# Gated cross-attention and NF4 feed-forward: K and V projected first, K's second half in one transfer, context loaded ahead of x

## The diff under test

The load order changes: context and two K blocks go first, x fourth, then K's second half as one transfer of 512 KB. The later order of pieces, chunks and scales is another too. TensorE projects K, V, Q0, Q1, Q2 in that order, with the first two scores inside Q1 and Q2. The transposes of normalised x move from the K projection into the V projection. The opening filler goes from 12 to 9 matmuls, and 4 come between the two halves of K. ScalarE's copies follow the new order, and the counts are other numbers.

```diff
-PROJECTIONS = [("k", 0), ("q", 0), ("q", 1), ("v", 0), ("q", 2)] + [...]
+PROJECTIONS = [("k", 0), ("v", 0), ("q", 0), ("q", 1), ("q", 2)] + [...]
-TURN_AT = 1
+BLOCKS_ALONE = 2
-WARM_UP, WARM_BETWEEN = 12, 6
+WARM_UP, WARM_IN_FIRST, WARM_BETWEEN = 9, 4, 6
-ACT_COUNTS = (0, 4, 0, 0, 0, 4, 0, 0, 2, 0, 2, 1, 0, 3, 3, 1, 3, 0, 1, 2, 2, 0, 3, 3,
-    1, 3, 0, 3, 3, 0, 0, 3, 2, 0, 1, 2, 2, 4, 0, 3, 0, 5, 4, 2, 4, 1, 2, 3, 2)
-DVE_COUNTS = (0, 0, 0, 2, 1, 1, 3, 2, 2, 5, 4, 4, 2, 6, 2, 8, 2, 3, 2, 1, 0, 0, 0, 4,
-    2, 0, 6, 6, 6, 4, 8)
+ACT_COUNTS = (1, 1, 0, 2, 3, 0, 0, 0, 0, 3, 0, 1, 0, 4, 5, 1, 0, 0, 4, 1, 0, 0, 4, 2, 0, 4, 0, 3, 1, 2, 0, 2, 3,
+    0, 1, 2, 1, 5, 0, 5, 5, 0, 5, 1, 6, 0, 3, 3)
+DVE_COUNTS = (0, 0, 0, 4, 0, 0, 4, 0, 8, 0, 2, 5, 7, 0, 4, 4, 2, 5, 2, 0, 5, 0, 0, 0, 2, 7, 0, 9, 4, 4)
-LOADS = "xtpcppppppscpppccppppcpcpppsppcppcppcppppcppcpppcpcpppcpppcccccscc"
+LOADS = "tbbxppcppppcpppspcppcpcppppscpppcppcppcppppcpppcppcppcppppcccsccccc"
 # SyncE
+            def load_block(e):
+                sp.dma_start(piece[0][:, e, :], weights[0][0][:, e * D:(e + 1) * D]).then_inc(block_in[e], 16)
 # ScalarE
             fill()
+            proj_copy(("k", 0))
+            fill()
             xn_copy(y_ps, slice(0, KT), 1)
             fill()
-            proj_copy(("k", 0))
+            proj_copy(("v", 0))
             fill()
             proj_copy(("q", 0))
...
-                if s == 1:
-                    fill()
-                    proj_copy(("v", 0))
-                if s in (1, NG - 1):
+                if s == NG - 1:
                     fill()
                     p_copy(s - 1)
...
-                if 2 <= s <= NG and s != NG - 1:
+                if 1 <= s <= NG and s != NG - 1:
 # TensorE
             def project(what, between=None):
...
+                        if k == KT // 2 and g == 0:
+                            xn_turn(y_ps, slice(0, KT), 2)
...
-                        if i == 0:
+                        if (i, e) == (0, BLOCKS_ALONE):
+                            keep_busy(y2_ps, WARM_IN_FIRST)
+                        if i == 0 and e < BLOCKS_ALONE:
                             pe.wait_ge(block_in[e], 16)
                         elif e % 2 == 0:
                             piece_wait(i, e // 2)
-                        if (i, e) == (0, TURN_AT):
-                            xn_turn(y_ps, slice(0, KT), 2)
...
             project(("k", 0))
+            project(("v", 0))
             pe.wait_ge(xn_t_done, 1)
             project(("q", 0))
             for s in range(SLOTS):
                 if s == 0:
                     project(("q", 1), between=0)
                 if s == 1:
-                    project(("v", 0), between=1)
+                    project(("q", 2), between=1)
...
-                if s == 1:
-                    project(("q", 2))
```

More of the change, by code:

```diff
@@ L34, in projected_in @@
     return [(name, 1) for name in "kv" if SECOND[name] == s] + ([("q", s + 1)] if s + 1 < NG else [])
-PROJECTIONS = [("k", 0), ("q", 0), ("q", 1), ("v", 0), ("q", 2)] + [what for s in range(2, NG) for what in projected_in(s)]
+PROJECTIONS = [("k", 0), ("v", 0), ("q", 0), ("q", 1), ("q", 2)] + [what for s in range(2, NG) for what in projected_in(s)]
 PIECES = PROJECTIONS[:5] + [p for s in range(2, NG + 1) for p in projected_in(s) + [("d", s - 2)]] + [("d", NG - 1)]
@@ L104 @@
         DVE_STEPS.insert(DVE_STEPS.index((CHUNK_PART.index(part), "scale")), (part, "spread"))
-ACT_COUNTS = (0, 4, 0, 0, 0, 4, 0, 0, 2, 0, 2, 1, 0, 3, 3, 1, 3, 0, 1, 2, 2, 0, 3, 3,
-    1, 3, 0, 3, 3, 0, 0, 3, 2, 0, 1, 2, 2, 4, 0, 3, 0, 5, 4, 2, 4, 1, 2, 3,
-    2)
-DVE_COUNTS = (0, 0, 0, 2, 1, 1, 3, 2, 2, 5, 4, 4, 2, 6, 2, 8, 2, 3, 2, 1, 0, 0, 0, 4,
-    2, 0, 6, 6, 6, 4, 8)
+ACT_COUNTS = (1, 1, 0, 2, 3, 0, 0, 0, 0, 3, 0, 1, 0, 4, 5, 1, 0, 0, 4, 1, 0, 0, 4, 2, 0, 4, 0, 3, 1, 2, 0, 2, 3,
+    0, 1, 2, 1, 5, 0, 5, 5, 0, 5, 1, 6, 0, 3, 3)
+DVE_COUNTS = (0, 0, 0, 4, 0, 0, 4, 0, 8, 0, 2, 5, 7, 0, 4, 4, 2, 5, 2, 0, 5, 0, 0, 0, 2, 7, 0, 9, 4, 4)
 def shares(counts, steps):
@@ L178, in build @@
         x_in, ctx_in, out_done = sem("x_in"), sem("ctx_in"), [sem(f"out_done{half}") for half in range(2)]
-        block_in = [sem(f"block_in{e}") for e in range(NE)]
+        block_in = [sem(f"block_in{e}") for e in range(BLOCKS_ALONE)]
         piece_in = [[sem(f"piece_in{i}_{half}") for half in range(2)] for i in range(RING)]
@@ L250, in load_absmax @@
                     sp.dma_start(absmax[row:P:QUADRANT, at:at + n], scales[row][:, :]).then_inc(absmax_in[part], 16)
-            half_pieces, chunks, groups = iter(range(2 * len(PIECES))), iter(range(CHUNKS)), iter(range(len(SCALE_PARTS)))
+            half_pieces, chunks, groups = iter(range(1, 2 * len(PIECES))), iter(range(CHUNKS)), iter(range(len(SCALE_PARTS)))
+            blocks = iter(range(BLOCKS_ALONE))
             for what in LOADS:
@@ L255, in _ @@
                     sp.dma_start(flat(ctx[:, :, :]), ctx_t[:, 0:KT * S]).then_inc(ctx_in, 16)
+                elif what == "b":
+                    load_block(next(blocks))
                 elif what == "p":
@@ L557, in piece_wait @@
             def piece_wait(n, half):
-                pe.wait_ge(piece_in[n % RING][half], 16 * (n // RING + (n % RING != 0)))
+                loads_before = (n % RING, half) == (0, 0)
+                pe.wait_ge(piece_in[n % RING][half], 16 * (n // RING + 1 - loads_before))
             def project(what, between=None):
@@ L565, in project @@
                     pe.wait_ge(proj_copied, n - 2)
+                g = what[1]
                 bank, w = proj_ps[n % 3], piece[i % RING]
```

## What the kernel has to compute

```python
# per batch element: x (128, 512), ctx (128, 512), float32
Q = (layernorm(x) @ Wq.T)             # 8 groups x 4 heads of 128
K, V = ctx @ Wk.T, ctx @ Wv.T         # 8 groups of 128
probs = softmax(causal(Q K.T * 128 ** -0.5))
x = x + tanh(g_xattn) * ((probs @ V) @ Wd.T)
# feed-forward, M = 1792; each weight is NF4_CODE[q] * absmax, by blocks of 64
g, u = layernorm(x) @ Wg.T, layernorm(x) @ Wu.T
x = x + tanh(g_ffn) * ((silu(g) * u) @ Wffn_down.T)
```

## The kernel as it stood

| | before |
|---|---|
| time, median of 3 runs | 144.68 us (144.29 to 144.96) |
| profiled execution: span of its slowest core | 143.4 us (cores 141.7 to 143.4) |
| PE (TensorE matmul) busy | 135.0 us, 94% |
| DVE (VectorE) busy | 112.9 us, 79% |
| ACT (ScalarE) busy | 114.5 us, 80% |
| DMA | 34.05 MB, busy until about 107 us |
| waits of PE in total | 3.1 us for weights, 1.5 for the identity, 0.3 for q_t |

### Its profile

How to read it: one execution, slowest core, us unless ns; L and a number is a source line. 1 busy time by engine, 2 the same in 40 slices (tenths; PEclk the granted TensorE clock), 3 DMA queues, 4 the chain that set the end, 5 groups by cost and what they waited for, 6 DMA issues and landing times.

```text
span 143.4 us, 2055 instructions; the slowest of 8 cores (141.7 to 143.4 us)
## 1 busy us (share of the span) xinstructions
PE 135.0 (94%) x674; PEld 92.8 (65%) x674; DVE 112.9 (79%) x191; ACT 114.5 (80%) x191; POOL 5.7 (4%) x13
## 2 busy tenths in 40 slices
PE   5767999999999999999999999999999999999990
PEld 5667997788759958855957846447644454774450
DVE  0413008897979999999969979899997999999952
ACT  4048118999999978999999999998499989999300
POOL 8400000000000000000000000000200000000000
PEclk9996999999999999999999999999999999999999
DMA  4999999999999999999999999999940000000002
GB/s 131 217 293 322 327 339 327 323 359 344 336 338 315 337 300 327 346 321 348 322 338 314 350 345 327 337 321 334 307 171 9 0 0 0 0 0 0 0 0 73
DMA packets 9833, 34.05 MB, mean 237 GB/s; under 512 B 1104, under 2 KB 1360, under 8 KB 9688
## 3 DMA queue, kind: packets, MB, share of 16 engines
q1 hardware_dynamic: 9824, 33.94, 72.9%
HBM read 33.67 MB, written 0.26 MB: 237 GB/s over the span
## 4 chain that ended last, share of the span: by engine, by line
PE 81%; ACT 7%; DMA 6%; SPq 1%; issue 1%; DVE 1%; DVEq 0%
PE bank L586 21%; PE bank L643 17%; PE bank L619 17%; PE bank L705 8%; DMA piece<-weights 6%; PE bank L596 5%; PE bank L611 4%; PE bank L632 2%; PE bank L573 2%; ACT prob L337 2%; PE bank L604 2%; ACT bent L313 2%; ACT line L313 1%; PE bank L651 1%; PE bank L657 1%
## 5 line engine op out<-in xcount | busy, mean ns | idle before, releaser
L429 DVE SCALAR_TENSOR_TENSOR line<-line,held 128x1024 f32<-128x1024 f32 x21 | 25.7, 1223 | 7.1 <-ACT held L313 6.7
L586 PE MATMUL bank<-xn_t,piece 128*128 128x128 f32 x256 | 29.9, 275 | 0.0
L586 PEld LDWEIGHTS bank<-xn_t,piece 128*128 128x128 f32 x256 | 29.3, 192 | 0.5 <-issue 0.5
L619 PE MATMUL bank<-piece,o_t 128*128 128x512 f32 x56 | 26.3, 592 | 0.0
L446 DVE SCALAR_TENSOR_TENSOR ff_w<-line,absmax 128x1024 f32<-128x1024 f32 x21 | 25.6, 1219 | 0.2
L433 DVE SCALAR_TENSOR_TENSOR line<-line,bent 128x1024 f32<-128x1024 f32 x21 | 25.6, 1218 | 0.0
L643 PE MATMUL bank<-ff_w,xn_t 128*128 128x512 f32 (+1 forms) x64 | 24.6, 540 | 0.0
L313 ACT ACTIVATE held<-held 128x1024 f32<-128x1024 f32 x21 | 22.2, 1059 | 1.0 <-DVE held L425 1.0
L313 ACT ACTIVATE bent<-ff_w 128x1024 f32<-128x1024 int32 x21 | 22.2, 1059 | 0.6 <-DMA ff_w<-ff_q 0.6
L313 ACT ACTIVATE line<-ff_w 128x1024 f32<-128x1024 int32 x21 | 22.2, 1059 | 0.0
L313 ACT ACTIVATE bent<-bent 128x1024 f32<-128x1024 f32 x21 | 22.2, 1058 | 0.0
(11 more groups left out here) (58 smaller groups left out, 116.2 us busy)
## 6 DMA issues: line engine op xcount, KB each, us to landing
piece<-weights SPq DMA_DIRECT2D x38, 512.0 KB, 12.1
ff_w<-ff_q SPq DMA_DIRECT2D x21, 512.0 KB, 13.3
piece<-weights SPq DMA_DIRECT2D x4, 256.0 KB, 7.0
absmax<-down_scales SPq DMA_DIRECT2D x1, 1024.0 KB, 21.2
xs<-x SPq DMA_DIRECT2D x1, 257.0 KB, 3.3
ctx<-ctx_t SPq DMA_DIRECT2D x1, 256.0 KB, 3.8
out<-xs SPq DMA_DIRECT2D x1, 192.0 KB, 1.9
absmax<-up_scales SPq DMA_DIRECT2D x2, 40.0 KB
```

Of the source, the lines that this page charges most:

```text
L429: nc.vector.scalar_tensor_tensor(total, total, CEILING, held[c % 2][:, :], ALU.min, ALU.add).then_inc(summed, 1)
L586: mm = nc.tensor.matmul(bank[:, e * P:(e + 1) * P], w[:, e, k * P:(k + 1) * P], tokens[:, k, :], start=(k == 0), stop=(k == KT - 1))
L619: mm = nc.tensor.matmul(y_ps[:, :], o_t[g % 2][:, e, :], piece[i % RING][:, e, :], start=(g == 0 and e == 0), stop=(g == NG - 2 and e == N ...
```

## A guess before measuring

TensorE was taken as the bound after the opening. 1.77 + 1.67 - 0.60 gave 2.84 us, or 1.1 if V's second half is late; 1.9 was likeliest, so 142.8 us, range 141.4 to 144.8.

## On the chip

The edit cost 1.2% of the run time.

| | before | after |
|---|---|---|
| time, median | 144.71 us (144.29 to 144.96, 4 runs) | 146.49 us (146.38 to 147.19, 4 runs) |
| ratio, 95% interval | | 1.0115 (1.0078 to 1.0152) |
| span of the profiled execution, slowest core | 143.4 us | 144.9 us |
| PE, DVE, ACT busy | 135.0, 112.9, 114.5 us | 135.6, 112.2, 114.6 us |

The change makes the kernel slower by 1.15%, 1.8 us.

The account below looks back on a forecast made before the run.

Parts of the forecast that it names:

- VectorE's idle time earlier makes that possible.: At the end: chunks come one to three transfers later, yet VectorE's earlier idle time lets the reset counts finish them earlier.
- The sum of 2.84 us: In the opening: 1.77 us from K's earlier second half plus 1.67 from full clock, less 0.60 for the transposes.
- K's second half was to start 1.77 us earlier: In the opening: K's second half ends as deep in the queue as chunk 0 did, so starts about 1.77 us earlier.
- 1.67 us were to come from the clock: In the opening: filler matmuls in the gap let K's second half run at full clock, giving 1.67 us more.
- The transposes of x were priced at 0.60 us: In the opening: the transposes, hidden in the wait before, come into TensorE's stream and cost 0.60 us.
- V's second half was expected at 15.8 us: In the opening: V's second half, wanted at about 14.1 us, lands at about 15.8 and takes 1.7 us back.
- All later tensor work is the same: After the opening: TensorE's later work is unchanged, so what the opening gives moves the end; no size of its own.
- What the opening gives moves the end: From opening to end: time won by TensorE in the opening shortens the kernel, 1.9 us taken as likeliest.
- The way to the other side: Dequantisation, fed later, doesn't keep up, or opening waits lower the clock longer: 2 us beyond the gain, 145.9 us; slower 0.10.

## Looking back

### Why the prediction was wrong

**The main cause.** Of the 2.0 us that a typical core lost, 1.4 are lost to the new counts of dequantisation steps from the third group on. Up to the end of the attention they place ScalarE's steps mostly two behind the old ones at the same stage of TensorE. In the kernel before with these counts alone, ScalarE stands idle for 1.17 and 0.64 us between 33 and 38 us and has little room to catch up. In the changed kernel the last chunk's scaling starts at 138.20 instead of 136.50 us. TensorE, which had about 0.3 us of slack there, ends its last product 1.56 us later. Put alone into the kernel before, these counts gave three runs of 146.46 to 147.09 us beside one of 145.39 of the kernel before, with the same waits of 0.66 and 0.51 us in the down products. With about 4 us of late dequantisation work left out of the changed kernel the waits were gone, and the stretch from the third group's scores to TensorE's end was back at 107.1 us from 108.5. The other 0.6 us are lost in the opening, which was to give the gain.

**"VectorE's idle time earlier makes that possible."** This is the step that failed. The prediction saw that the slack at the end was small and that the new counts must finish the chunks earlier than the loads bring them; it then took for granted that they do, and put the term at nothing. It was 1.4 us. Idle time in an engine that works in order is no reserve: it lies in front of an instruction that waits, and only a step placed there can use it. With the steps of chunk 1 nearly empty, 3.7 us less for ScalarE, its first step on chunk 3 started 6.59 us after the third group's scores instead of 6.67, and the end did not move. The running sums of the counts could have been read off the diff: at ScalarE's third group of exponentials 12 steps are due by the old counts and 10 by the new ones, at the fifth copy of Q 23 and 21, at the sixth group of exponentials 34 and 32.

**The sum of 2.84 us,** cut to 1.1 to 2.8 by a late second half of V, was the second miss. On cores at full clock the third group's scores started 0.6 us later (median 32.29 against 31.65), and not earlier. Its terms:

- K's second half was to start 1.77 us earlier, since chunk 0 had landed by 9.83 us at the same depth in the queue. By the medians over the cores it started 1.2 us earlier (10.12 against 11.34), on the profiled cores 0.89. The same depth did mean about the same time, but only to within the spread between cores: chunk 0 was taken up at 9.59 to 10.84 us on the six cores that waited for it, K's second half now at 9.58 to 10.97. The Trainium skill, page "DMA: Bandwidth & Descriptors", section "Two DMAs through the same engine are not ordered", says that nothing orders transfers across the 16 DMA engines; no run here tests that order, and the spread is not in conflict with it.
- 1.67 us were to come from the clock. The profiled core, the slowest, is one of two on which the clock had fallen before; on the six others K's second half ran at or near full speed already, and there was nothing to win. After the change one core of eight fell to 0.50. There four fillers ended at 8.42, and TensorE stood idle for 2.29 us.
- The transposes of x were priced at 0.60 us; from start to start they take 0.44 of TensorE's time.
- V's second half was expected at 15.8 us, by a depth of 0.77 MB behind an earlier transfer. By the order of the loads it is 0.52 MB, which gives 15.1. It let TensorE go on at 14.60 to 16.17 us on the seven cores at full clock, after 0.33 to 1.40 us of waiting. That wait was foreseen.
- "All later tensor work is the same" is true of the work and not of its order. TensorE now waits 0.81 us for the first copy of transposed probabilities, on every core, because no projection lies any more between transposing and using them; before it waited 0.3 us there, for a copy of Q. This term was missing.

**"What the opening gives moves the end"** held as far as the cores show it, but there was nothing to give. Core by core the changed kernel's last product ended 108.52 to 108.60 us after the third group's scores, whether these started at 31.65 or at 33.02 us: the dequantisation follows TensorE's stages, and a core that is early at the scores is early by as much at the end. Whether a larger lead would last, with weights and chunks landing no sooner, no run shows. What the step left out is that the other engines' late work is added on top. TensorE's busy share, 94%, does not show that. The Trainium skill, page "Perfetto Trace Analysis", section "Identifying the Most-Contended Engine", says that the matmul busy share is a bad measure for TensorE, and wants its weight loads read instead. They were busy for 64% of the span of the changed kernel, below VectorE's 77% and ScalarE's 79%, and the trace agrees as far as TensorE waits for VectorE at the end.

**The way to the other side** that the prediction named, a dequantisation that doesn't keep up, at 145.9 us with a chance of 0.10, is what happened, at 146.49. Its reason was another one. The sentence had the dequantisation fed later; but after chunk 0 the changed kernel's profiled core shows only one wait of VectorE for a chunk, 0.86 us at 22.07, and none of ScalarE. The steps stood too late in ScalarE's and VectorE's order.

**Why the counts could not simply stay.** Some chunks land later in the new order of loads. With the old later counts on the changed kernel, and two steps moved forward, ScalarE waited 2.29 us for chunk 10, TensorE 1.60 us for a copy behind it, and the kernel took 147.69 us, 1.0159 of before. So the loads and the counts hang together: the pieces of weights went ahead of the chunks, TensorE did not get faster by it, and the steps of some chunks had to stand later. That they had to stand as late as the new counts put them is not shown: ScalarE starts chunk 10 at 79.78 us in the changed kernel, 1.1 us later than the 78.68 at which it had landed with the old counts.

### What to carry to other kernels

When an engine looks like the only bound, look at the last thing that it takes from each other engine, and by how much that was early: here it was 0.3 us, so a delay of 1.7 us in VectorE's last step showed almost in full. In engines that work in order, compare the running sums of interleaved steps at equal stages before and after; where steps are missing ahead of a wait, the engine stands idle, and a nearly full one does not make it good. When independent work is moved, look at what it covered: here a projection had covered a copy. Read a term of the opening on all cores and not on the slowest one alone; the clock's 1.67 us could stand on two of eight at most. And move a chunk's transfer back only as far as the first step that waits for it.

### What was not expected of the hardware

The lower clock in the opening cost little where TensorE waited for weights anyway. On the one core of the changed kernel at 0.50 between 12 and 14 us, K's second half and V's first took 5.3 us from start to start instead of 3.6. It scored the third group at 33.02 us. On the two cores at full clock whose K half landed nearest to its own (10.56 and 10.97, against 10.71), TensorE waited 1.40 and 0.93 us for V's second half and scored at 32.88 and 32.81: of 1.7 us 0.1 to 0.2 was left.

The cores differ in when the same transfer lands: K's second half let TensorE go on at 9.58 us on one core and at 10.97 on another of the same execution of the changed kernel. The third group's scores start at 31.72 and 32.81 us on these two, and the last product ends at 140.25 and 141.35: the difference stays to the end.
